# Moving query and key behind each change of array shape in a split-float attention kernel

**Profile.** The page is one execution under the profiler, slowest core; times in us unless marked ns, Lnnn a source line. Parts: engine busy times, 40 slices in busy tenths (PEclk is TensorE's granted clock), DMA queues, the critical chain, the costliest instruction groups (busy, mean ns, idle before and its releaser), DMA issues.

```text
span 433.5 us, 13620 instructions; the slowest of 8 cores (432.0 to 433.5 us)
## 1 busy us (share of the span) xinstructions
PE 414.3 (96%) x4828; PEld 357.8 (83%) x4828; DVE 357.4 (82%) x816; ACT 300.5 (69%) x1299; POOL 304.5 (70%) x581
## 2 busy tenths in 40 slices
PE   8888999999999999999999999999999999999975
PEld 7767888888888888888888888888888888777764
DVE  4889888888888988988888888889888988666653
ACT  4713876777677767767776776777777666777783
POOL 4923877777867886787777778777867876566661
PEclk9999999999999999999999999999999999999997
DMA  7425666567646775665776676657666645465553
GB/s 194 129 78 115 164 148 175 163 159 188 177 128 185 173 185 142 167 179 142 196 178 152 167 189 178 159 147 189 159 159 170 170 123 141 116 152 151 155 152 108
DMA packets 106997, 68.28 MB, mean 158 GB/s; under 512 B 73905, under 2 KB 90546, under 8 KB 106930
## 3 DMA queue, kind: packets, MB, share of 16 engines
q1 hardware_dynamic: 106930, 67.41, 60.4%
HBM read 17.04 MB, written 16.78 MB: 78 GB/s over the span
## 4 chain that ended last, share of the span: by engine, by line
PE 84%; ACT 5%; DVE 5%; POOL 2%; DMA 1%; issue 1%; SPq 0%; DVEq 0%
PE o_bank L546 15%; PE s_banks L509 14%; PE t_banks L521 11%; PE vru_banks L495 9%; PE qk_bank L484 7%; PE qk_bank L486 6%; PE qk_bank L485 6%; PE vru_banks L497 6%; PE vru_banks L496 6%; ACT attn L312 3%; DVE qk L356 1%; DMA x_in<-x 1%; ACT u_exp L335 1%; PE vru_banks L509 1%; POOL x_lo L249 1%; DVE vr L372 1%
## 5 line engine op out<-in xcount | busy, mean ns | idle before, releaser
L260 POOL TENSOR_SCALAR attn<-attn,row_inv,unary 128x128 f32<-128x128 f32 x504 | 221.0, 458 | 106.3 <-DVE row_inv L391 106.3
L312 ACT ACTIVATE attn<-s_banks,neg_max 128x128 f32<-128x128 f32 x472 | 166.0, 377 | 51.6 <-DVE neg_max L385 51.6
L306 ACT COPY attn_t<-t_banks 128x512 f32<-128x512 f32 x128 | 75.8, 601 | 47.2 <-PE t_banks L521 46.3
L372 DVE TENSOR_TENSOR vr<-vru_banks,bvru 128x512 f32<-128x512 f32 x120 | 82.8, 690 | 27.7 <-PE vru_banks L497 22.6
L312 ACT ACTIVATION_READ_ACCUMULATOR attn<-s_banks,neg_max 128x1 f32 x472 | 101.6, 215 | 0.0
L249 POOL TENSOR_TENSOR x_lo<-x_in,x_hi 128x512 fp32r<-128x512 f32 x64 | 82.6, 1295 | 14.1 <-ACT x_hi L292 14.1
L356 DVE TENSOR_TENSOR qk<-qk_bank,offset 128x512 f32<-128x512 f32 x128 | 86.4, 675 | 1.6 <-PE qk_bank L486 0.7
L385 DVE TENSOR_REDUCE neg_max<-s_banks 128x4 f32<-128x512 f32 x118 | 75.8, 684 | 13.4 <-PE s_banks L509 13.4
L495 PE MATMUL vru_banks<-wvru_hi,x_lo 128*128 128x258 f32 x240 | 78.5, 327 | 5.1 <-DVE u_logit L378 3.9
L521 PE MATMUL t_banks<-ident,attn 128*128 128x128 f32 x512 | 77.5, 276 | 2.1 <-issue 1.4
L521 PEld LDWEIGHTS t_banks<-ident,attn 128*128 128x128 f32 x512 | 62.7, 142 | 16.5 <-issue 1.5
(11 more groups left out here) (62 smaller groups left out, 421.1 us busy)
## 6 DMA issues: line engine op xcount, KB each, us to landing
x_in<-x SPq DMA_DIRECT2D x64, 256.0 KB, 3.2
qk<-qk SPq DMA_DIRECT2D x128, 128.0 KB, 3.4
v<-vr SPq DMA_DIRECT2D x256, 64.0 KB, 2.1
out<-o_sb SPq DMA_DIRECT2D x64, 256.0 KB, 3.2
wvru<-w_vru SPq DMA_DIRECT2D x1, 129.0 KB, 2.4
wqk<-w_qk SPq DMA_DIRECT2D x1, 128.0 KB, 4.9
b_row<-b_vru SPq DMA_DIRECT2D x1, 1.0 KB
bqk<-b_qk SPq DMA_DIRECT2D x1, 2.0 KB, 5.3
```

Source lines behind the costliest of these rows:

```text
L260: last = nc.gpsimd.tensor_scalar(attn[:, c % ATTN_RING, g, b, :], attn[:, c % ATTN_RING, g, b, :], row_inv[:, c % ROW_RING, g, b:b + 1], u ...
L312: last = nc.scalar.activation(attn[:, c % ATTN_RING, g, b, :], score_banks(c)[:, g * BANK + b * N:g * BANK + (b + 1) * N], ACT.Exp, bias=n ...
L372: nc.vector.tensor_tensor(vr[:, u % VR_RING, :, batches, :].rearrange("p c b d -> p b c d"), by_bank[:, :, 0:VR].rearrange("p k (c d) -> p ...
```

**Starting point.**

| what | before |
|---|---|
| time, median of 3 | 437.86 us |
| profiled execution, its time / its span | 435.5 us / 433.5 us |
| PE busy | 414.3 us (96%) |
| PEld busy | 357.8 us (83%) |
| DVE busy | 357.4 us (82%) |
| ACT busy | 300.5 us (69%) |
| POOL busy | 304.5 us (70%) |
| 150 to 250 us: PE busy, matmuls | 99.42 us, 1186 |
| 150 to 250 us: DVE / ACT / POOL busy | 87.76 / 72.56 / 75.38 us |
| 415 to 425 us: PE busy | 6.42 us |
| 425 to 430 us: granted PE clock | 0.66 |

**Task.**

```python
unary = inputs @ unary_w.T + unary_b
unary_weight = softmax(unary, axis=1).reshape(bs * n_head, -1, 1)
query = (inputs @ wq_w.T + wq_b).reshape(bs * n_head, -1, dph)
key = (inputs @ wk_w.T + wk_b).reshape(bs * n_head, -1, dph)
value = (inputs @ wv_w.T + wv_b).reshape(bs * n_head, -1, dph)
mu_query = query - query.mean(axis=1, keepdims=True)
mu_key = key - key.mean(axis=1, keepdims=True)
pair_weight = softmax(einsum('bnd,bmd->bnm', mu_query, mu_key) / sqrt(dph), axis=2)
attn = unary_weight + pair_weight
output = (attn @ value).reshape(bs, -1, attn_dim) + inputs @ res_w.T + res_b
```

**Patch.** TensorE's step becomes: scores, weighted sums, query, first values, all eight transposes, key, second values, and then a span's small products. Before, it was: scores, weighted sums, first values, query, a span's small products, four transposes, second values, key, four transposes. The small products now share the first transpose bank, and the reading of logits and turned weights moves one step later. VectorE and ScalarE are reordered to match: VectorE's step is now maxima, output, centring of query, first inverse, first values, sums, second inverse, centring of key, second values, with the maximum of the logits (second group of a span), the copy of the turned weights (third) ahead of the maxima, and the offsets (first) and the softmax of the logits (second) between. ScalarE issues the loads of the inputs, and takes the sums of groups 9, 10 and 11 too. The last steps of TensorE, ScalarE and VectorE are written out: scores of the last groups go ahead, and VectorE takes five of the copies of the transposes.

```diff
-        second_bank = t_banks[:, BANK:2 * BANK]
+        first_bank = t_banks[:, 0:BANK]
...
-            return u in (3, 5, 7)
+            return u in (3, 5, 7, 9, 10, 11)
...
+        def copied_by_vector(d, pair):
+
+            return d in (GROUPS - 4, GROUPS - 3) or (d, pair) == (GROUPS - 1, 1)
...
@@ ScalarE
-                if exists(t - 1):
-                    attn_t_copy(t - 1, 1)
                 if exists(a):
                     high_part(a)
                     if on_scalar(a):
                         sums(a)
+                if ahead >= X_RING and exists(ahead):
+
+                    act.wait_ge(lo_ready, ahead - X_RING + 1)
+                    wait(act, xsum_ready, ahead - X_RING + 1 - scalar_sums(ahead - X_RING))
+                    wait(act, xsum_share_ready, scalar_sums(ahead - X_RING))
+                    act.dma_start(x_in[:, ahead % X_RING, :, :], x[ahead]).then_inc(x_loaded[ahead % X_RING], DMA)
...
-                if exists(c):
-                    exponentials(c, 0)
-                if s % SPAN == 0 and exists(s):
+                if s % SPAN == 1 and exists(s):
                     act.wait_ge(u_max_ready, span(s))
...
                 if exists(c):
+                    exponentials(c, 0)
                     exponentials(c, 1)
                 if exists(t):
                     attn_t_copy(t, 0)
+                    attn_t_copy(t, 1)
+
+            for c in (GROUPS - 3, GROUPS - 2, GROUPS - 1):
+                exponentials(c, 0)
+                exponentials(c, 1)
+            attn_t_copy(GROUPS - 2, 0)
+            attn_t_copy(GROUPS - 2, 1)
+            attn_t_copy(GROUPS - 1, 0)
...
@@ TensorE, in a step
                 if exists(c):
                     scores(c)
                 if exists(d):
                     weighted(d)
+                if exists(s):
+                    project(s, QUERY)
                 if exists(u):
                     values(u, 0)
+                if exists(t):
+                    turn_attn(t, 0)
+                    turn_attn(t, 1)
                 if exists(s):
-                    project(s, QUERY)
+                    project(s, KEY)
+                if exists(u):
+                    values(u, 1)
...
-                if exists(t):
-                    turn_attn(t, 0)
-                if exists(u):
-                    values(u, 1)
-                if exists(s):
-                    project(s, KEY)
-                if exists(t):
-                    second_bank_read(s)
-                    turn_attn(t, 1)
...
+            a, b, c, d = range(GROUPS - 4, GROUPS)
+            scores(b)
+            weighted(a - 1)
+            turn_attn(a, 0)
+            turn_attn(a, 1)
+            scores(c)
+            scores(d)
+            weighted(a)
+            turn_attn(b, 0)
+            turn_attn(b, 1)
+            weighted(b)
+            turn_attn(c, 0)
+            turn_attn(c, 1)
+            weighted(c)
+            turn_attn(d, 0)
+            turn_attn(d, 1)
+            weighted(d)
```

More of the change, by code:

```diff
@@ L135, in attention_kernel @@
         attn_t_ready, attn_t_copied = sem("attn_t_ready"), sem("attn_t_copied")
+        attn_t_share_copied = sem("attn_t_share_copied")
         o_ready, o_copied = sem("o_ready"), sem("o_copied")
@@ L140, in attention_kernel @@
         unary_turned, unary_copied = sem("unary_turned"), sem("unary_copied")
-        second_bank = t_banks[:, BANK:2 * BANK]
-        logits_turned = second_bank[0:SPAN_BS, 0:NH * F].rearrange("p (h n) -> p h n", h=NH)
-        means = second_bank[:, 0:2 * NH * SPAN_BS].rearrange("p (w n) -> p w n", w=2)
-        weights_turned = second_bank[:, 0:NH * SPAN_BS].rearrange("p (g b) -> p g b", g=NH)
+        first_bank = t_banks[:, 0:BANK]
+        logits_turned = first_bank[0:SPAN_BS, 0:NH * F].rearrange("p (h n) -> p h n", h=NH)
+        means = first_bank[:, 0:2 * NH * SPAN_BS].rearrange("p (w n) -> p w n", w=2)
+        weights_turned = first_bank[:, 0:NH * SPAN_BS].rearrange("p (g b) -> p g b", g=NH)
         DMA = 16
@@ L151, in attention_kernel @@
         FIRST = -SPAN - 1
-        LAST = GROUPS + 5
         def span(t):
@@ L176, in on_scalar, with wait_copied @@
         def on_scalar(u):
-            return u in (3, 5, 7)
+            return u in (3, 5, 7, 9, 10, 11)
         def scalar_sums(u):
             return sum(on_scalar(w) for w in range(u + 1))
+        def copied_by_vector(d, pair):
+            return d in (GROUPS - 4, GROUPS - 3) or (d, pair) == (GROUPS - 1, 1)
+        def wait_copied(eng, d, pair):
+            if exists(d):
+                so_far = [copied_by_vector(i // 2, i % 2) for i in range(2 * d + pair + 1)]
+                if copied_by_vector(d, pair):
+                    eng.wait_ge(attn_t_share_copied, sum(so_far))
+                else:
+                    eng.wait_ge(attn_t_copied, len(so_far) - sum(so_far))
         def late(c):
@@ L213, in _ @@
                 load(t)
-            for s in range(FIRST, LAST + 1):
-                e, ahead = s - 6, s + SPAN + X_RING
+            for s in range(FIRST, GROUPS + 5):
+                e = s - 5
                 if exists(e):
@@ L229, in _ @@
                     token_values(s - 2)
[L230 to L235, removed]
             for r in range(OUT_RING):
@@ L276, in constants @@
                 nc.gpsimd.tensor_scalar(b_centred[:, KEY:], b_centred[:, KEY:], 1.0 / NH, None, ALU.mult).then_inc(constants_ready, 1)
-            for s in range(FIRST, LAST):
+            for s in range(FIRST, GROUPS + 3):
                 if exists(s + SPAN + 1):
@@ L298, in sums @@
                         at = u % SPAN * GROUP + b
-                        last = nc.scalar.activation(attn[:, u // 2 % ATTN_RING, g, b, 0:FH],
+                        if u < SPAN:
+                            unused = attn[:, u // 2, g, b, 0:FH]
+                        else:
+                            unused = attn_t[:, (u - SPAN) // 2 % 2, b, g, half(u % 2)]
+                        last = nc.scalar.activation(unused,
                                                     x_in[:, u % X_RING, b, g * FH:(g + 1) * FH], ACT.Copy,
@@ L315, in exponentials @@
                 last.then_inc(exp_done, 1)
-            for s in range(FIRST, LAST):
+            for s in range(FIRST, GROUPS):
                 a, c, t = s + SPAN + 1, s - 3, s - 4
-                if exists(t - 1):
-                    attn_t_copy(t - 1, 1)
+                ahead = s + SPAN + X_RING
                 if exists(a):
@@ L411, in output, with attn_t_copy @@
                     ALU.add).then_inc(o_copied, 1)
-            for s in range(FIRST, LAST):
+            def attn_t_copy(d, pair):
+                dve.wait_ge(attn_t_ready, 2 * d + pair + 1)
+                nc.vector.tensor_copy(attn_t[:, d % 2, 2 * pair:2 * pair + 2, :, :].rearrange("p b g n -> p (b g n)"),
+                                      t_banks[:, pair * BANK:(pair + 1) * BANK]).then_inc(attn_t_share_copied, 1)
+            for s in range(FIRST, GROUPS):
                 u, c, d = s + SPAN, s - 3, s - 5
                 j = s % SPAN
+                if j == 1 and exists(s):
+                    dve.wait_ge(u_turned, span(s))
+                    nc.vector.tensor_reduce(u_neg_max[:, :], logits_turned,
+                                            AX.X, ALU.max, negate=True).then_inc(u_max_ready, 1)
+                if j == 2 and exists(s):
+                    dve.wait_ge(unary_turned, span(s))
+                    nc.vector.tensor_copy(unary[:, s // SPAN % 2, :, :], weights_turned).then_inc(unary_copied, 1)
                 if exists(c):
                     maxima(c)
-                if exists(c - 1) and shared(c - 1):
-                    weights(c - 1, 1)
+                if j == 0 and exists(s):
+                    dve.wait_ge(mean_ready, span(s))
+                    wait(dve, qk_copied, 2 * (s - SPAN))
+                    nc.vector.scalar_tensor_tensor(
+                        offset[:, s // SPAN % 2, :, :, :].rearrange("p w g b -> p w (g b)"),
+                        means,
+                        -1.0 / N,
+                        b_centred[:, :].unsqueeze(2).broadcast_to([A, 2, NH * SPAN_BS]),
+                        ALU.mult, ALU.add).then_inc(offset_ready, 1)
                 if exists(d):
                     output(d)
-                if exists(u):
[L423 to L428, removed]
                 if exists(s):
@@ L433, in _ @@
                     inverse(c, 0)
[L434 to L446, removed]
                 if exists(u):
-                    values(u, 1)
-                if exists(c):
-                    inverse(c, 1)
-                if j == 0 and exists(s):
+                    values(u, 0)
+                if j == 1 and exists(s):
                     dve.wait_ge(u_exp_done, 2 * span(s))
                     nc.vector.reciprocal(u_inv[:, :], u_sum[:, :]).then_inc(u_inv_ready, 1)
-                if exists(s):
-                    centre(s, KEY)
-                if j == 0 and exists(s):
```

(55 more changed lines are left out.)

**After the run.** The edit saved 1.4% of the run time.

The kernel after takes 430.18 us (median of 4 runs, 429.7 to 431.5), the kernel before in the same comparison 437.76 us: 7.6 us less. The comparison puts the ratio at 0.9856, with a 95% interval of 0.9823 to 0.9889 (the two medians alone give 0.9827). In some executions the cores of one die show a lower clock and the kernel takes 4 to 8% longer; all medians in this document are of the others. The profiled execution of after, 431.5 us, is the slowest of the four; its slowest core spans 429.7 us and the others 424.0 to 427.1 us, and in the other three the slowest core spans 427.9 to 428.3 us.

A forecast was written before the change was run, and what follows sets the result against it. The prediction took TensorE as the limit in the long middle, busy 99.4% of 100 us. It summed 437.9 - 3 (bookkeeping) - 2 (transposes) - 2 (end) = 430.9 us and predicted 431 us, range 426 to 437.

The forecast's parts named there:

- Term 1: Span bookkeeping in the other transpose bank, spread over two groups: about 3 us of TensorE's waits, once per span, go.
- Term 2: TensorE's two blocks of four transposes become one of eight: 0.02 to 0.04 us a group, about 2 us in all.
- Term 3: At the end, exponentials of three groups back to back and copies on VectorE: last exponentials done about 2 us earlier.
- Loads issued by ScalarE: Issuing the loads on ScalarE was said to cost it little, as it has slack; no time in the sum.
- The strongest way to be slower: VectorE's extra work at a span's second group stalls TensorE 0.2 us per group, late copies: about 442 us; slower 0.12.

**Why the prediction was right.**

The forecast was 431 us (426 to 437), and 430.18 us was measured. Direction and size are right. Of its three terms one (the bookkeeping) was about right; one (a single block of transposes) was a gain that came, but not by what was to bring it; one (the end) had the wrong sign. A gain of 2.6 us in the late groups had no term, and the loads on ScalarE, which cost 1.9 us or more, stood at nothing. That the sum came out within 1 us is partly luck.

**The main cause.** TensorE's long middle, 48 groups in which it hardly waits, got 5.7 us shorter (302.7 to 297.0 us, mean of the cores), for two reasons. Moving the span bookkeeping to the other bank and reading it a step later, put alone into the kernel before, took 2.5 us from this stretch and brought the kernel to 433.6 us from 437.7 (a further 1.2 us came while the pipeline filled, unexplained). The rest is that four transposes no longer stand right ahead of the scores: putting them back there, against a kernel that had them one block earlier, made the middle 4.1 us longer (301.3 against 297.2), and the kernel took 436.1 us. TensorE shows no wait there either way, so it is a cost between TensorE's own blocks; why the place has this price is not shown. The two don't add up exactly to 5.7; they were measured on different orders of the other blocks. A further 2.6 us came from the eight late groups, which have no values to compute.

**What the change is named for is worth next to nothing.** With values put back ahead of query and of key, and all else as after, the middle took 297.5 us against 297.0 and the kernel 428.8 us. Which projection follows a change of shape didn't bring the gain.

**Term 1, the bookkeeping in the other bank, 3 us less waiting: right in size, 2.5 us in the middle.** The step with the logits went from 6.86 to about 6.3 us. But the waits that it was read from were mostly the wrong ones. The 3.2 us that TensorE waited for VectorE's centring came seven times, and the forecast took seven for the number of spans. All seven, with all of the 3.2 us, lie behind 355 us, in the late groups. The 2.0 us for the exponentials were at the spans, 1.7 of them in the middle. The step with the logits took 0.7 us more than an ordinary step (6.86 against 6.12), and the view lists at most 0.3 us of it; the rest never showed as a wait.

**Term 2, eight transposes in one block, 2 us for one interruption less: the step that failed.** Split around key again, the ordinary steps stayed at 6.08 us and the kernel at 429.9 us. The forecast also set a distance between starts (0.53 us for four) beside a recorded length (1.09 us for eight); by starts, eight take 0.79 us up to key. It isn't the number of blocks that counts in the middle but what stands behind them: 0.36 us up to key, 0.53 us up to the scores for the same four. Four transposes up to the scores had been read as the price of transposes, when part of it was the price of the place. By the Trainium skill, page "TensorEngine Tiling (Array Packing)", section "Key Properties", changing the tiling mode, and not just the tile, drains TensorE. The traces agree that a change costs, 0.09 to 0.17 us, and add that it depends on what ran before it: from values to the scores 0.09 us are lost, and from four transposes to the scores 0.17 us more pass than from the same four to key.

**The late groups, no term.** There the block of eight does count. Without values, key has only transposes between itself and query, and needs VectorE to have centred query first. Eight cover that, four leave a wait of 0.42 us; a late step takes 4.89 us against 5.32. This is what the 3.2 us of waits were, so the waits that the forecast gave to term 1 were in fact removed by the block of term 2.

**Term 3, the end, 2 us: wrong sign.** The end written out was to finish the last exponentials 2 us earlier. With the end as the loop had made it, and all else as after, the kernel took 428.2 us, so writing it out costs 2.0 us here. The forecast took the pauses between the last exponentials for the limit and moved the scores forward. But scores need query and key crossed between halves of partitions by DMA, and SyncE issues these in order with the values and the stores, at 4.3 us a group at best and 6.8 once. The late steps had just become shorter, 4.89 us, and on four cores the queue fell 2.6 to 5.4 us behind VectorE; these waited 2.4 to 2.7 us before the scores of group 63, the other four 0.5 to 1.3 us. Issuing that crossing first moved the wait to the values (3.7 us on one core) and left the time at 429.9 us. So the written-out end gave back what the late steps had gained: with the transposes split and the late steps slow again (5.32 us), the queue was never more than 0.2 us behind, the stretch behind them was 2.3 us shorter and the time the same. With such late steps the forecast has a point: the written-out end needed 19.4 to 19.9 us from the scores of group 61 on, the loop's end 20.6 in the kernel before on its cores at full clock. What it missed is that two of its own gains compete for one queue.

**Loads issued by ScalarE, said to cost it little: wrong.** With them back on SyncE, and all else as after, the kernel took 426.4 us, 3.8 us less. The forecast weighed ScalarE's busy share (69%) and not that an issue waits in order. While the pipeline fills, it holds back the high parts that GpSimd and TensorE need, and the scores of group 0 start 1.9 us later (37.5 us against 35.6). A further 1.5 us, in the last stretch, stays open: that stretch was as short (20.3 us) in the kernel with values ahead of query and key, whose loads are on ScalarE, so the difference may be one between executions.

**The strongest way to be slower**, VectorE falling behind by 0.2 us a group and late copies of the transposes, about 442 us, didn't come. VectorE was busy 89.9 of 100 us in the middle, and TensorE shows no wait for it or for a copy from 50 to 350 us.

**What to carry to other kernels.**

Where one engine is the limit and never seems to wait, measure from start to start between like blocks, step by step, for each kind of step; four transposes were recorded as 0.60 us long in both places, and the next block started 0.36 us behind their start in one and 0.53 us in the other. Before using a count of waits, ask in which window they lie: seven waits were taken for seven spans and were seven late groups. And when a stage gets shorter, price the in-order queue that feeds it (here 4.3 to 6.8 us of issues a group against a step of 4.89 us), and don't put an issue that must wait into the program of an engine that others wait for.

**What the runs showed of the hardware that was not expected.**

- The same four transposes of 128x128 were followed after 0.36 us by a product on the full array and after 0.53 us by one on 64 rows; behind a small product of 32 rows, after 0.58 us.
- An issue of one DMA mostly held SyncE for 0.58 to 0.68 us (one store 1.35), and four in a row for 2.4 to 4.0 us. On the core that waited longest, a crossing was issued 5.4 us after its data were ready: the queue of issues was late, and not only the transfer.
- An idle stretch at the end seems to cost twice. In after, the four cores that waited 2.4 to 2.7 us before the last scores needed 15.2 to 16.1 us from there to the end, the four that waited 0.5 to 1.3 us only 14.0 to 14.4. On core 0 the granted clock was 0.69 and 0.62 from 410 to 420 us, between its two levels of 1.2 and 2.4 GHz, after TensorE had been busy for only 2.4 of the 5 us from 405 to 410; on the other three with long waits it was 0.74 to 0.76 from 410 to 415 us; on core 3, which waited 0.7 us, it was 1.00. In the kernel before, cores with a mean clock of 0.994 to 0.995 also ended later, in 13.7 us and not 12.3.
